# Second-layer merges and sums taken for two slots at once in a recommendation tower

### What does this kernel compute?

```python
def _cin_forward(inputs, filters):          # filters: (1, 32*32, 128), (1, 32*128, 128)
    x0 = prev = inputs                      # (1024, 32, 32)
    outs = []
    for W in filters:
        z = jnp.einsum('bhd,bmd->bhmd', x0, prev)
        b, h, m, d = z.shape
        cur = jax.nn.relu(jnp.einsum('bpd,pn->bnd', z.reshape(b, h * m, d), W[0]))
        prev = cur
        outs.append(cur)
    return jnp.sum(jnp.concatenate(outs, axis=1), axis=-1)
...
h = jnp.concatenate([z, dense_ctx], axis=1)
h = jnp.maximum(h @ W_top1 + b_top1, 0.0)
h = jnp.maximum(h @ W_top2 + b_top2, 0.0)
y = h @ W_top3
```

### Which lines change?

The merge and the sum are issued once for two slots, over 256 columns of PSUM, in each even slot but the first. `acc` has four places in place of two, `sum2_rows` keeps even and odd slots apart, and a join of 128 columns adds the two at the end of each block. The waits that count merges and sums are adapted.

```diff
+SUMS = BLOCK_SLOTS // 2 + 1
...
-        acc = sb("acc", [P, 2, 2, N2], F32)
+        acc = sb("acc", [P, 4, 2, N2], F32)
...
-        sum2_rows = sb("sum2_rows", [P, 2, N2], F32)
+        sum2_rows = sb("sum2_rows", [P, 2, 2, N2], F32)
...
+        pair_ends = ps[:, T_BANK, 0:2 * P].rearrange("p (s n) -> p s n", s=2)
...
-                    before = acc[:, g % 2, chain, :]
-                to = chains_end(g) if q == MACS - 1 else acc[:, g % 2, chain, :]
+                    before = acc[:, g % 4, chain, :]
+                to = chains_end(g) if q == MACS - 1 else acc[:, g % 4, chain, :]
...
             def merge(g):
-                dve.wait_ge(mac, MACS * (g + 1))
-                nc.vector.tensor_tensor(chains_end(g), chains_end(g), acc[:, g % 2, 0, :],
+
+                dve.wait_ge(mac, MACS * (g + 2))
+                nc.vector.tensor_tensor(pair_ends, pair_ends, acc[:, g % 4:g % 4 + 2, 0, :],
                                         ALU.add).then_inc(merged, 1)

             def sum2(g):
+
                 k = g // BLOCK_SLOTS
-                rows = sum2_rows[:, k % 2, :]
-                dve.wait_ge(merged, g + 1)
+                rows = sum2_rows[:, k % 2, :, :]
+                dve.wait_ge(merged, g // 2 + 1)
...
-                    dve.wait_ge(summed, g)
-                    nc.vector.scalar_tensor_tensor(rows, chains_end(g), 0.0, rows, ALU.max,
+                    dve.wait_ge(summed, SUMS * k + g % BLOCK_SLOTS // 2)
+                    nc.vector.scalar_tensor_tensor(rows, pair_ends, 0.0, rows, ALU.max,
                                                    ALU.add).then_inc(summed, 1)
+
+            def join_sum2(k):
+                rows = sum2_rows[:, k % 2, :, :]
+                dve.wait_ge(summed, SUMS * (k + 1) - 1)
+                nc.vector.tensor_tensor(rows[:, 0, :], rows[:, 0, :], rows[:, 1, :], ALU.add).then_inc(summed, 1)
...
-                    if g and q == 1:
-                        merge(g - 1)
-                    if g and q == 3:
-                        sum2(g - 1)
+                    if g and g % 2 == 0 and q == 1:
+                        merge(g - 2)
+                    if g and g % 2 == 0 and q == 3:
+                        sum2(g - 2)
+                    if g and g % BLOCK_SLOTS == 0 and q == 5:
+                        join_sum2(block_of(t) - 1)
...
-            merge(SLOTS - 1)
-            sum2(SLOTS - 1)
+            merge(SLOTS - 2)
+            sum2(SLOTS - 2)
+            join_sum2(BLOCKS - 1)
...
-                pe.wait_ge(summed, BLOCK_SLOTS * (k + 1))
+                pe.wait_ge(summed, SUMS * (k + 1))
...
-                nc.tensor.transpose(s2_ps, sum2_rows[:, k % 2, :], eye[:]).then_inc(s2_turned, 1)
+                nc.tensor.transpose(s2_ps, sum2_rows[:, k % 2, 0, :], eye[:]).then_inc(s2_turned, 1)
...
-            pe.wait_ge(merged, SLOTS)
+            pe.wait_ge(merged, SLOTS // 2)
```

More of the change, by code:

```diff
@@ L535, in sum2 @@
                         dve.wait_ge(s2_turned, k - 1)
-                    nc.vector.tensor_scalar(rows, chains_end(g), 0.0, None, ALU.max).then_inc(summed, 1)
+                    nc.vector.tensor_scalar(rows, pair_ends, 0.0, None, ALU.max).then_inc(summed, 1)
                 else:
-                    dve.wait_ge(summed, g)
-                    nc.vector.scalar_tensor_tensor(rows, chains_end(g), 0.0, rows, ALU.max,
+                    dve.wait_ge(summed, SUMS * k + g % BLOCK_SLOTS // 2)
+                    nc.vector.scalar_tensor_tensor(rows, pair_ends, 0.0, rows, ALU.max,
                                                    ALU.add).then_inc(summed, 1)
+            def join_sum2(k):
+                rows = sum2_rows[:, k % 2, :, :]
+                dve.wait_ge(summed, SUMS * (k + 1) - 1)
+                nc.vector.tensor_tensor(rows[:, 0, :], rows[:, 0, :], rows[:, 1, :], ALU.add).then_inc(summed, 1)
             for t in range(2):
```

### Where does the old version spend its time?

One profiled execution on the slowest core, in us unless ns is written; L12 is line 12 of the kernel. 1 busy time (PEld: TensorE's weight loads), 2 busy tenths in 40 slices (PEclk: granted clock), 3 DMA queues, 4 the chain that ended last, 5 costly groups with the idle time before them and its releaser, 6 DMA issues.

```text
span 1736.4 us, 27883 instructions
## 1 busy us (share of the span) xinstructions
PE 1671.1 (96%) x6932; PEld 1294.7 (75%) x6932; DVE 1583.6 (91%) x5222; ACT 1312.0 (76%) x4440; POOL 1494.4 (86%) x1106
## 2 busy tenths in 40 slices
PE   0599999999999999999999999999999999999999
PEld 0377777777777777777777777777777777777784
DVE  0599999999999999999999999999999999999992
ACT  1478777877787877787787788788777778878872
POOL 7897899999999999999999999998999987777771
PEclk9999999999999999999999999999999999999999
DMA  4521221222122122122212212212221211221000
GB/s 113 170 82 41 82 82 54 71 79 74 55 82 81 41 85 82 56 69 82 73 53 82 79 46 82 82 56 65 85 74 51 82 59 61 79 80 57 20 1 1
DMA packets 84374, 119.52 MB, mean 69 GB/s; under 512 B 13201, under 2 KB 34321, under 8 KB 84082
## 3 DMA queue, kind: packets, MB, share of 16 engines
q1 hardware_dynamic: 75586, 112.73, 20.3%
q0 software_dynamic: 8192, 4.21, 1.6%
q10 hardware_dynamic: 432, 0.79, 0.1%
HBM read 109.29 MB, written 8.39 MB: 68 GB/s over the span
## 4 chain that ended last, share of the span: by engine, by line
PE 95%; POOL 2%; DMA 1%; issue 1%; DVE 1%; SPq 0%; ACT 0%; DVEq 0%
PE ps L605 27%; PE ps L607 27%; PE ps L606 27%; PE ps L598 6%; POOL emb L260 2%; PE ps L593 2%; PE ps L592 2%; PE ps L595 2%; PE ps L589 1%; PE ps L679 1%; DMA x_by_field<-x_t 1%; DVE acc L520 0%; PE ps L637 0%; PE ps L638 0%; DMA x_rep<-x_by_field 0%
## 5 line engine op out<-in xcount | busy, mean ns | idle before, releaser
L361 ACT ACTIVATE scaled<-ps,emb 128x128 f32<-128x128 f32 x4096 | 1174.6, 378 | 333.4 <-PE ps L607 327.5
L520 DVE SCALAR_TENSOR_TENSOR acc<-ps,emb,acc 128x128 f32<-128x128 f32 x3328 | 953.3, 342 | 47.3 <-PE ps L607 44.8
L605 PE MATMUL ps<-w_lo,p_hi 128*128 128x512 f32 x2048 | 860.7, 420 | 5.8 <-ACT scaled L361 3.5
L607 PE MATMUL ps<-w_hi,p_lo 128*128 128x512 f32 x2048 | 803.1, 392 | 0.0
L606 PE MATMUL ps<-w_hi,p_hi 128*128 128x512 f32 x2048 | 800.8, 391 | 0.0
L267 POOL TENSOR_TENSOR scaled<-scaled 128x1024 f32<-128x1024 f32 x256 | 616.2, 2407 | 115.1 <-ACT scaled L361 112.6
L605 PEld LDWEIGHTS ps<-w_lo,p_hi 128*128 128x128 f32 x2048 | 384.6, 188 | 137.2 <-issue 31.3
L606 PEld LDWEIGHTS ps<-w_hi,p_hi 128*128 128x128 f32 x2048 | 384.8, 188 | 107.6 <-issue 30.4
L607 PEld LDWEIGHTS ps<-w_hi,p_lo 128*128 128x128 f32 x2048 | 384.4, 188 | 85.7
L270 POOL TENSOR_TENSOR scaled<-scaled 128x512 f32<-128x512 f32 x256 | 349.8, 1366 | 20.1
L260 POOL DMA_INDIRECT emb<-table,ids_sb x256 | 249.0, 973 | 50.0 <-issue 21.1
(11 more groups left out here) (55 smaller groups left out, 703.5 us busy)
## 6 DMA issues: line engine op xcount, KB each, us to landing
x_rep<-x_by_field SPq DMA_DIRECT2D x381, 256.0 KB, 3.8
x_by_field<-x_t SPq DMA_DIRECT2D x128, 64.0 KB
emb<-table,ids_sb POOLq DMA_INDIRECT x256, 2.4
scaled<-filt SPq DMA_DIRECT2D x1, 2048.0 KB, 13.0
t_w<-w_top SPq DMA_DIRECT2D x2, 512.0 KB, 11.0
x_rep<-x_by_field ACTq DMA_DIRECT2D x3, 256.0 KB, 5.8
w_in<-filt SPq DMA_DIRECT2D x1, 384.0 KB, 3.9
w_in<-filt_t SPq DMA_DIRECT2D x1, 384.0 KB, 4.0
```

What stands on the lines that cost most here:

```text
L361: one = nc.scalar.activation(scaled[:, g % 3, H_BANK * c + j, :], ps[:, A_AT + n % A_RING, j * N2:(j + 1) * N2], ACT.Copy, scale=field_sca ...
L520: nc.vector.scalar_tensor_tensor(to, ps[:, D_AT + n % D_RING, j * N2:(j + 1) * N2], field_scalar(g, H_BANK * (A_BANKS + c) + j), before, A ...
L605: nc.tensor.matmul(to, p_hi[:, t % 2, cols], w1_lo[:, c, :], start=True, stop=False)
L607: return nc.tensor.matmul(to, p_lo[:, t % 2, cols], w1_hi[:, c, :], start=False, stop=True)
```

### What were the times without the change?

| | |
|---|---|
| time, median of 3 runs | 1737.9 us (1737.83 to 1738.03) |
| profiled execution, time / span | 1738.2 us / 1736.4 us |
| TensorE matmuls, busy | 1671.1 us, 96% |
| VectorE, busy | 1583.6 us, 91% |
| GpSimd, busy | 1494.4 us, 86% |
| ScalarE, busy | 1312.0 us, 76% |
| TensorE in the chain that ended last | 95% |
| granted TensorE clock | 1.00 |

### What did the forecast say?

The prediction took TensorE to bound the kernel where the change acts; from 1737.9 us, only 0.7 us of waits and perhaps another 1 us could come off. It forecast 1737.0 us, between 1733.5 and 1739.0 us.

### Did it help?

New time over old: 0.9971, so close to no change.

| | before | after |
|---|---|---|
| time, median of 8 runs each | 1737.82 us (1736.82 to 1738.03) | 1732.78 us (1731.74 to 1733.61) |
| profiled execution, span | 1736.4 us | 1731.1 us |
| first product of the second layer starts at | 64.5 us | 63.2 us |
| from there to the start of the last product | 1637.9 us | 1633.8 us |

The kernel became faster: the ratio is 0.9971, with a 95% interval of 0.9961 to 0.9982, so 5.0 us or 0.29%. The start of the profiled execution, which the change does not touch, was 1.3 us shorter. In the traces of all six kernels of this study the first product starts between 62.6 and 64.9 us, so that is scatter, and it was lost again within four slots: TensorE starts on VectorE's first bank of slot 4 at 104.58 us before and at 104.75 us after. The gain comes steadily behind that.

A forecast was written before the change was run, and what follows sets the result against it.

The forecast's parts named there:

- The sizes of the wide operations: VectorE's merge and sum over 256 columns: about 423 and 414 ns, so a pair costs 305 ns less than now.
- All of this is VectorE time that TensorE did not wait for.: The 39 us of VectorE work saved over 128 pairs should reappear as VectorE idle time.
- VectorE … is the one that waits.: VectorE, nearly as full as TensorE, lost 47.3 us ahead of its multiply-adds, nearly all waiting for TensorE's products.
- The price of what could come off the end: From the kernel's time: 0.7 us of TensorE's waits and perhaps another 1 us of delays too short to be listed.
- The joins: Eight short additions, about 0.3 us each, giving back about 2 us of the VectorE time saved.
- The end: After the last pair: its wide operations and join take some 0.6 us more, covered by 2.7 us of slack.
- The way to end slower: Even slots' start: banks come free 0.27 us later; if TensorE waited in all 128, 1772 us; chance of slower 0.08.

### Why was the prediction wrong?

**The main cause.** In the kernel before, VectorE made TensorE wait once in nearly every tile of four slots (56 of 64), 0.14 us each time: about 8 us. In slot 1 (counted from 0) VectorE has three 512-column operations of the first layer (0.68 us each) on top of its multiply-adds, and there it came too late to free a PSUM bank for slot 2; in a tile in the middle of the execution the weight load for that bank started 0.26 us late. The merge and sum in slot 1, 290 + 281 = 571 ns, were enough to make the difference. Pairing moved them out of slot 1 into the even slots; VectorE's idle time lay in slot 0. With the pairing kept and each wide operation split in two narrow ones, so that VectorE did more work than before the change, the kernel took 1732.66 us, as fast as with the whole change (1732.78). With the wide operations put into the odd slots instead it took 1756.58 us. With 2 x 281 ns of useless work put back into slot 1 it took 1742.1 us.

**The joins give part back.** The join, one addition of 128 columns, stands in the first slot of the next block. Without the joins the kernel took 1729.46 us. So the move is worth 8.3 us (1737.78 - 1729.46), and the joins cost 3.3 us of it; 5.0 us are left. The traces agree: each of the six blocks with a join of 0.82 us takes 0.5 us longer than without joins.

Point by point:

- *The sizes of the wide operations.* Forecast 423 and 414 ns, measured 420 and 411 ns. This step held, but it did not matter.
- *"All of this is VectorE time that TensorE did not wait for."* This is the step that failed. It rested on the matmuls' waits for VectorE's multiply-adds, 0.7 us in three. The weight loads' waits for them in the same trace were 21.1 us in 68, and the 56 late loads at one place of the tile cost about 8 us. Matmul ends are modelled, about 0.39 us after the start where the next may start after 0.23 us, so a wait of a few hundredths of a microsecond hides behind them. The mean of a bank's first matmul, 420 ns against 391 and 392 ns for the other two, is no good sign of it: of the 57 us of difference in 2048 matmuls, these late starts are about 6 us (56 x 0.11). The Trainium skill, "Perfetto Trace Analysis", section "Identifying the Most-Contended Engine", says that the matmuls' busy share is a poor measure of how near a kernel is to TensorE's peak, because matmuls are pipelined, and points to the weight loads' busy share, among others. The trace agrees on the matmuls: they were busy 96% of the span before and after. The weight loads' busy share, 75% both times, did not show the change either; their waits for VectorE did, with 21.1 us before and 7.9 us after.
- *"VectorE … is the one that waits."* True of the sum, not of the place. VectorE's idle time, 47.3 us ahead of its multiply-adds, lay almost wholly in slot 0 (43.5 us before the third bank there, counted over the trace); one slot later it was too late. Both engines waited, in turns, in nearly every tile.
- *The price of what could come off the end,* 0.7 us plus a guess of 1 us, was too small by that error: 8.3 us came off before the joins took their part.
- *The joins,* forecast at 0.3 us each and free, took 0.69 us on the mean and cost 3.3 us in all.
- *The end.* That the last pair and join stay covered held: 2.3 us were left.
- *The way to end slower,* waits for the banks that come free at the start of even slots, did not appear: counted over the traces, there are two, both in the last tile, before and after. The reason given, that the odd slot is relieved, is not shown: with two useless merges put back into slot 1 there were no more than two either. But followed to the bank which slot 1 frees, that relief would have given the gain.

### What carries over to other kernels?

Where TensorE is fed through a short ring of banks, read its waits at the weight loads, and look at whether they recur at one place of the loop; here a matmul that started 0.03 us late, together with its weight load, cost 0.14 us. On an engine that is nearly as full as the bottleneck, ask where in the loop it is late and where it idles: moving 571 ns out of the late stretch gained what taking 311 ns (2 x 571 - 831) off each pair by width did not. A small new operation just ahead of the late stretch, the join, cost more than half of its length (3.3 of 5.6 us), so place it, and choose its operands, with care.

### What did the runs show of the hardware?

The join, 128 columns with both inputs in SBUF, took 0.29 us when GpSimd had finished and about 0.82 us in six blocks. In these six, and in the seventh, where it took 0.32 us, it started during GpSimd's add of 512 columns and ended 0.15 us after it (counted over the trace). A merge of as many columns in the kernel before, with one input in PSUM, took 283 to 306 ns, 290 ns on the mean; 232 of these 256 merges lay wholly inside an add of GpSimd on the same buffer as above, `scaled`. No run gives the join an input in PSUM, so it rests on this comparison that its operands are the cause. The Trainium skill, "SBUF — State Buffer", section "Who interferes with whom", says that a VectorE instruction with two SBUF inputs contends with a GpSimd instruction that reads SBUF, that the contention is an exclusive lock, and that the order of issue decides which of the two blocks. The trace agrees: the first join's 0.82 us is the rest of GpSimd's add, 0.67 us, and 0.15 us more.
